# Cross-attention with packed bf16 terms: one queue and strided rows for the key transfers, and six batches in a turn of the loop

## The chip, the core and the metric

The kernel runs on one core of a Trainium2 chip. The metric is the device time of one execution in microseconds (us). The engines are TensorE (PE for its matmuls, PEld for its weight loads), VectorE (DVE), ScalarE (ACT), GpSimd (POOL) and SyncE (SP), which here only issues DMAs.

## The reference, cut to what matters

The reference is a chain of four transformer-like blocks over a batch of 32 with 100 query tokens of 128 channels each and a context of 1444 tokens. Three of the four blocks hold a cross-attention with 16 heads of 8 channels:

```python
q = (xq @ Wq + bq).reshape(B, 100, 16, 8)
kv = (ctx @ Wkv + bkv).reshape(B, 1444, 2, 16, 8)      # ctx as it is, or after a layer norm
scores = einsum('bqhd,bkhd->bhqk', q, k) / sqrt(8)
out = einsum('bhqk,bkhd->bqhd', softmax(scores, -1), v).reshape(B, 100, 128)
```

The first cross-attention takes the context as it is, the second takes a layer norm of it, the third a layer norm with scale and shift per batch.

## The kernel before, in words

The kernel is a row of stages, each with its own program for every engine and a barrier at both ends. The three cross-attention stages, `cross_attend`, take about 4.8 ms of the 7.4 ms between them. The change touches them alone.

**How a product is made.** The scores are wanted at float32 accuracy from bf16 products, so q and k are each cut into three bf16 parts (`qp`, `kp`), and six products of parts are summed (`TERMS = 6`, `K_PART`, `Q_PART`). With 8 channels a head that makes 48 rows of the contraction, plus two rows (`MROWS`) that carry minus the row maximum. A pair of heads stands in one tile `kx` (keys) and `qx` (queries): head a of the pair in rows 64a to 64a+63. The parts lie in a channel-major order (`PERM`: row 64a + 8d + pair), and DMAs inside SBUF bring part `K_PART[j]` into the rows of term j of `kx`. Before, term j has the rows 64a + 2 + 8j to 64a + 9 + 8j (`slot_rows(a, j)`), so each DMA (L920 on SP, L981 on POOL) reads 64 rows of `kp` and writes 8 rows of `kx`, each as 8 runs of 3072 bytes. There are twelve of 192 KB per batch: SP issues those of terms 0 and 1 (`SP_PACKS`), POOL the other eight, counted by a semaphore of their own, `rest_in`. The queries go the same way in twelve DMAs of 12.5 KB (L927), after two that clear the shift rows (L924).

**How a batch runs.** A period of a cross stage has 24 units u (12 chunks of 128 keys, two halves of the heads). TensorE computes in period b, unit by unit: the products for the maxima of batch b+1 (L1047), read by VectorE (L1234, a transposing maximum from PSUM); the scores of batch b, `LATE = 8` units later, so that the units 0 to 7 still belong to batch b-1 (L1091), read by ScalarE's exponentials (L1181); and the products of the exponentials with the values (L1103). Between them stand the value projection of batch b+2 at units 11 to 13 (L1078), the key projection of batch b+3 at units 21 to 23 (L1070) and, where the context is normalised, its transposes at units 18 to 20 (L1061). The row maxima of batch b are reduced (L1226) at the head of period b, turned at unit 1 (L1054), written to DRAM by SP (L906), and read back into the shift rows of `qx` by four DMAs (L911); `scores` at unit 8 waits for them.

**What orders the transfers.** Keys of batch b+3 are projected at the end of period b, so in period b POOL cuts those of p = b+2 (L987 to L992), then q. In period b SP waits for the scores of batch b-1 to be done with the tile (`score_ps`, after unit 7), issues its four key transfers, waits for the q parts, issues the two clearing and the twelve query transfers, and last the load of the context: `load_channels(b + 3)` (L897, L898) in the first stage, `load_tokens(b + 4)` (L890, L892) in the two with a norm. POOL waits for the same `score_ps` and issues its eight key transfers, then normalises (`normalise`, L953 to L965). TensorE waits for all of them at unit 0 of the next period (`packed_in`, `rest_in`), and POOL before it overwrites the parts.

**The loop.** `run` writes the periods -4 to 0 out, then a hardware loop (`Fori`, L863) whose body holds three periods, since all tiles come in threes, and then the last five. With 32 batches that is nine turns of three.

## Time and profile before

| | us |
|---|---|
| median of 3 runs | 7416.75 |
| lowest, highest of them | 7410.77, 7420.22 |
| the profiled execution, its own time | 7406.21 |
| its span, first to last instruction | 7404.4 |
| first cross stage, eight turns of its loop (24 batches) | 1195.8 |
| second, likewise | 1115.8 |
| third, likewise | 1139.2 |

The profile is of one execution. Its page gives the busy time of each engine and the span in 40 slices. The other views are: windows (busy time of each engine, granted TensorE clock and DMA share in a stretch), waits (who waited for whom, in total), the timeline (instructions in order of time, merged, with the idle time ahead of them and what ended it) and the DMA view (issues, sizes, time from issue to landing). "issue" as a cause means that an engine waited for nothing that the profile shows.

### The profile page before, as it was taken

The numbers are of one execution on the slowest core, as the hardware profiler recorded it, in microseconds if no ns is written. First come the engines' busy times: TensorE is split into PE (matmuls) and PEld (weight loads), VectorE is DVE, ScalarE is ACT, GpSimd is POOL, SyncE is SP. The second block draws the span as 40 slices with busy tenths as digits, with TensorE's granted clock in tenths as the row PEclk, the third lists the DMA queues.
The fourth block names the chain that finished last, engine by engine and source line by source line (L and its number), as shares of the span: only waits on it lengthen the run. The fifth ranks groups of instructions, "written<-read, shape, count | busy, mean of one in ns | idle before, by whom it ended". The sixth has DMA issues, their size and how long they took to land. (4 is left out here: it accounts for less than half of the span.)

```text
span 7404.4 us, 182234 instructions
## 1 busy us (share of the span) xinstructions
PE 4757.1 (64%) x65296; PEld 2934.4 (40%) x65296; DVE 3894.5 (53%) x7508; ACT 3077.4 (42%) x6506; POOL 2364.9 (32%) x3063
## 2 busy tenths in 40 slices
PE   3653666666665455477777776556676477776776
PEld 2322444444342232244444443245454244444443
DVE  2644555555552265466666764222223466666664
ACT  1211455445552121155555554223212255555554
POOL 1104333333320110555555550000000555555550
PEclk6556888888886555588888997667686688888988
DMA  1104544544430020455555541033300455444541
GB/s 30 36 7 60 74 66 66 73 68 67 70 52 4 10 40 8 63 73 74 71 73 75 78 70 19 1 80 99 89 0 1 65 72 74 74 70 72 74 72 28
DMA packets 424135, 406.24 MB, mean 55 GB/s; under 512 B 195636, under 2 KB 365492, under 8 KB 423192
## 3 DMA queue, kind: packets, MB, share of 16 engines
q1 hardware_dynamic: 362008, 244.96, 18.1%
q0 software_dynamic: 61440, 151.24, 16.4%
q8 instruction: 539, 8.83, 0.6%
q14 instruction: 148, 1.21, 0.1%
HBM read 131.28 MB, written 2.25 MB: 18 GB/s over the span
## 5 line engine op out<-in xcount | busy, mean ns | idle before, releaser
L1234 DVE TRANSPOSE_TENSOR_REDUCE cross_block_max<-cross_psum 128x25 f32<-128x800 f32 x2304 | 2280.1, 1004 | 1687.3 <-PE cross_psum L1047 1637.7
L1181 ACT ACTIVATE cross_prob<-cross_psum 128x400 f32<-128x400 f32 x4608 | 2066.1, 501 | 1179.3 <-PE cross_psum L1091 1138.4
L1103 PE MATMUL cross_psum<-cross_prob,cross_v_and_ones 128*32 128x200 f32 x18432 | 1163.6, 371 | 222.6 <-issue 152.6
L1091 PE MATMUL cross_psum<-cross_q_packed,cross_k_packed 64*128 64x100 bf16 x18432 | 872.1, 217 | 389.8 <-ACT cross_prob L1181 205.9
L1047 PE MATMUL cross_psum<-cross_q_packed,cross_k_packed 64*128 64x100 bf16 x18432 | 882.4, 219 | 344.1 <-issue 202.5
L1047 PEld LDWEIGHTS cross_psum<-cross_q_packed,cross_k_packed 64*128 64x128 bf16 x18432 | 526.7, 100 | 1019.4 <-issue 590.9
L987 POOL CAST cross_k_part<-cross_k_rest 128x512 bf16<-128x512 f32 x288 | 177.0, 615 | 1884.0 <-ACT cross_k_rest L1156 1643.9
L1091 PEld LDWEIGHTS cross_psum<-cross_q_packed,cross_k_packed 64*128 64x128 bf16 x18432 | 567.1, 100 | 522.6 <-ACT cross_prob L1181 341.8
L1103 PEld LDWEIGHTS cross_psum<-cross_prob,cross_v_and_ones 128*32 128x32 f32 x18432 | 522.1, 117 | 476.2 <-issue 181.0
L1070 PE MATMUL cross_psum<-cross_ctx_channels,cross_w 128*128 128x512 f32 x576 | 385.0, 755 | 296.2 <-DMA cross_ctx_channels<-in_ctx_t 225.5
L981 POOL DMA_DIRECT2D cross_k_packed<-cross_k_part x768 | 432.7, 570 | 174.8 <-issue 83.1
L1156 ACT ACTIVATE cross_k_rest<-cross_psum,bias_columns 128x512 f32<-128x512 f32 x288 | 198.0, 688 | 490.2 <-PE cross_psum L1070 490.2
L1078 PE MATMUL cross_psum<-cross_w,cross_ctx_channels 128*128 128x128 f32 x2304 | 360.4, 303 | 58.3 <-issue 33.5
L992 POOL TENSOR_TENSOR cross_k_part<-cross_k_rest,cross_k_part 128x512 bf16<-128x512 f32 x288 | 333.9, 1159 | 52.4 <-POOL cross_k_part L992 34.3
L989 POOL TENSOR_TENSOR cross_k_rest<-cross_k_rest,cross_k_part 128x512 f32<-128x512 f32 x288 | 333.3, 1157 | 52.3 <-POOL cross_k_part L990 34.8
L1078 PEld LDWEIGHTS cross_psum<-cross_w,cross_ctx_channels 128*128 128x128 f32 x2304 | 302.5, 204 | 117.1 <-issue 68.5
L1160 ACT ACTIVATE cross_v_and_ones<-cross_psum 128x512 f32<-128x512 f32 (+1 forms) x288 | 163.8, 569 | 333.2 <-PE cross_psum L1078 333.2
L716 ACT ACTIVATE self_prob<-self_psum 100x800 f32<-100x800 f32 x128 | 105.4, 836 | 459.8 <-PE self_psum L687 459.8
L1061 PE MATMUL cross_psum<-constants,cross_ctx_tokens 128*128 128x128 f32 x768 | 161.2, 346 | 204.5 <-POOL cross_ctx_tokens L965 177.2
L246 POOL MEMSET pre_ln_minus_half<- 100x4 f32 x4 | 0.4, 102 | 901.6 <-POOLq L131 901.6
L1378 PE MATMUL attend_psum<-attend_prob_turned,attend_ctx_tokens 121*128 121x100 f32 (+1 forms) x768 | 169.7, 418 | 155.7 <-DMA attend_ctx_tokens<-in_ctx_n 155.7
L1070 PEld LDWEIGHTS cross_psum<-cross_ctx_channels,cross_w 128*128 128x128 f32 x576 | 100.1, 218 | 380.5 <-issue 137.4
(209 smaller groups left out, 5842.1 us busy)
## 6 DMA issues: line engine op xcount, KB each, us to landing
cross_k_packed<-cross_k_part POOLq DMA_DIRECT2D x768, 192.0 KB, 12.5
cross_k_packed<-cross_k_part SPq DMA_DIRECT2D x384, 192.0 KB
cross_ctx_tokens<-in_ctx_n SPq DMA_DIRECT2D x64, 704.0 KB, 4.7
attend_ctx_channels<-in_ctx_t SPq DMA_DIRECT2D x32, 722.0 KB
cross_ctx_channels<-in_ctx_t SPq DMA_DIRECT2D x32, 704.0 KB, 7.0
attend_ctx_tokens<-in_ctx_n SPq DMA_DIRECT2D x32, 665.5 KB
cross_q_packed<-cross_q_part SPq DMA_DIRECT2D x1152, 12.5 KB
self_q_packed<-self_q_part SPq DMA_DIRECT2D x192, 50.0 KB
```

The lines of the kernel that those rows point to most:

```text
L981: pool.dma_start(kx[(r + 2) % 3][slot_rows(a, j), :, :], kp[K_PART[j]][a * SLOT:(a + 1) * SLOT, :]).then_inc(rest_in, 16)
L987: klink(pool.tensor_copy(kp[0][:, k], krest[:, k]))
L989: klink(pool.tensor_tensor(krest[:, k], krest[:, k], kp[0][:, k], ALU.subtract))
L992: klink(pool.tensor_tensor(kp[2][:, k], krest[:, k], kp[1][:, k], ALU.subtract))
L1047: mm = pe.matmul(flat[:, o:o + TOK], kx[rn][rows, pr, k0:k0 + P], qx[rn][rows, pr, :], start=True, stop=True, tile_position=(a * SLOT, 0))
L1070: pe.matmul(ps[:, bank_of("K", u, t, r), :], W[:, 0:P], xt[:, t * TBLK:(t + 1) * TBLK], start=True, stop=True).then_inc(k_ps, 1)
L1078: mm = pe.matmul(ps[:, bank, c * P:(c + 1) * P], xt[:, k0:k0 + P], W[:, P:2 * P], start=True, stop=True)
L1091: mm = pe.matmul(ps[:, bank_of("S", u, a, r), i // 2 * TOK:(i // 2 + 1) * TOK], kx[rs][rows, pr, k0:k0 + P], qx[rs][rows, pr, :], start=Tr ...
L1103: mm = pe.matmul(ps[32 * j:32 * j + 32, SUM, half_ * 2 * TOK:(half_ + 1) * 2 * TOK], v[rv][:, c0:c0 + 32], prob[:, k % PROBS, :, j * TOK:( ...
L1156: act.activation(krest[:, t * TBLK:(t + 1) * TBLK], ps[:, bank_of("K", u, t, r), :], ACT.Identity, bias=col(bk)).then_inc(k_ready, 1)
L1181: act.activation(prob[:, k % PROBS, a, :], ps[:, bank_of("S", u, a, r), 0:GT], ACT.Exp, scale=ISQ).then_inc(prob_ready, 1)
L1234: dve.tensor_reduce(bmax[:, u, :], flat[:, base:base + 2 * GT].rearrange("p (k i) -> p k i", i=32), AX.X, ALU.max, apply_transpose=True).t ...
```

## The change

In the three cross stages:

- The rows of a term are strided: term j takes the rows j, j+8, ..., j+120 (`term_rows`), both heads of the pair at once; the shift rows are 6, 7, 70 and 71 (`shift_row`). One DMA then carries a whole term: it reads all 128 rows of a part and writes 16 rows of the tile. Six key transfers of 384 KB take the place of twelve of 192 KB, six query transfers of 25 KB that of twelve, and two shift transfers that of four.
- All key transfers are issued by SP, each as soon as its own part is cut (3, 9 or 12 steps of `kparts_ready`). POOL issues none, and `rest_in` and its waits are gone.
- In the first stage SP issues the context load between the key and the query transfers, not after them.
- The body of the loop holds six periods in place of three: four turns in place of nine, and eight periods in place of five written out behind them.

```diff
-            NPACK = (2 + 2 * TERMS + 2 * 2) * 16
-            NREST = 2 * (TERMS - 2) * 16
+            NPACK = (MROWS + 2 * TERMS) * 16
+            NSHIN = MROWS * 16
-            SP_PACKS = (0, 1)
+            def term_rows(j):
+                return slice(j, P, DH)
+            def shift_row(h):
+                return slice(TERMS + h, P, SLOT)
@@ run
-                    loops = (NB - 5) // 3
+                    loops = (NB - 5) // 6
                     with body.eng.Fori(0, loops) as i:
-                        for r in range(3):
-                            body(3 * i + (1 + r), (1 + r) % 3)
-                    for b in range(1 + 3 * loops, NB + 1):
+                        for r in range(6):
+                            body(6 * i + (1 + r), (1 + r) % 3)
+                    for b in range(1 + 6 * loops, NB + 1):
                         body(b, b % 3)
@@ sync, period
-                                for a in range(2):
-                                    for f in range(NHALF):
-                                        g0 = (NHALF * f + a) * GT
-                                        sp.dma_start(qx[r][a * SLOT:a * SLOT + MROWS, COLT * f:COLT * (f + 1), :],
-                                                     mflat[:, g0:g0 + GT].rearrange("h (p q) -> h p q", q=TOK)).then_inc(shift_in, 16)
+                                for h in range(MROWS):
+                                    sp.dma_start(qx[r][shift_row(h), :, :].rearrange("a (f p) q -> a f (p q)", f=NHALF),
+                                                 mflat[h, :].rearrange("(f a g) -> a f g", f=NHALF, a=2)).then_inc(shift_in, 16)
                             if prep:
                                 sp.wait_ge(score_ps, at(b * NU))
-                                sp.wait_ge(kparts_ready, at(p * NKPART + 3))
-                                sp.sem_inc(passed, 1)
-                                for j in SP_PACKS:
-                                    for a in range(2):
-                                        sp.dma_start(kx[rp][slot_rows(a, j), :, :],
-                                                     kp[K_PART[j]][a * SLOT:(a + 1) * SLOT, :]).then_inc(packed_in, 16)
+                                for j in range(TERMS):
+                                    sp.wait_ge(kparts_ready, at(p * NKPART + (3, 9, 12)[K_PART[j]]))
+                                    sp.sem_inc(passed, 1)
+                                    sp.dma_start(kx[rp][term_rows(j), :, :], kp[K_PART[j]][:, :]).then_inc(packed_in, 16)
+                            if soon and not normed:
+                                load_channels(b + 3)
+                            if prep:
                                 sp.wait_ge(qparts_ready, at((p + 1) * NQPART))
-                                for a in range(2):
-                                    sp.dma_start(qx[rp][a * SLOT:a * SLOT + MROWS, :, :], zeros[:, :, :]).then_inc(packed_in, 16)
-                                for a in range(2):
-                                    for j in range(TERMS):
-                                        sp.dma_start(qx[rp][slot_rows(a, j), :, :],
-                                                     qp[Q_PART[j]][a * SLOT:(a + 1) * SLOT, :]).then_inc(packed_in, 16)
+                                for h in range(MROWS):
+                                    sp.dma_start(qx[rp][shift_row(h), :, :], zeros[:, :, :]).then_inc(packed_in, 16)
+                                for j in range(TERMS):
+                                    sp.dma_start(qx[rp][term_rows(j), :, :], qp[Q_PART[j]][:, :]).then_inc(packed_in, 16)
                             if load and normed:
                                 load_tokens(b + 4)
-                            elif soon and not normed:
-                                load_channels(b + 3)
@@ gpsimd, period
-                                pool.wait_ge(rest_in, rest_before + p * NREST)
-                                def pack(j):
-                                    for a in range(2):
-                                        pool.dma_start(kx[(r + 2) % 3][slot_rows(a, j), :, :],
-                                                       kp[K_PART[j]][a * SLOT:(a + 1) * SLOT, :]).then_inc(rest_in, 16)
...
-                                pool.wait_ge(score_ps, at(b * NU))
-                                pool.sem_inc(passed, 1)
-                                for j in range(len(SP_PACKS), TERMS):
-                                    pack(j)
@@ tensor, maxima
                                     pe.wait_ge(packed_in, at((n + 1) * NPACK))
-                                    pe.wait_ge(rest_in, rest_before + (n + 1) * NREST)
```

## Rows read from the trace of the kernel before

**Rows 1.** The page: busy time, and the costliest groups of the cross stages.
```profile
PE 4757.1 (64%) x65296; PEld 2934.4 (40%) x65296; DVE 3894.5 (53%) x7508; ACT 3077.4 (42%) x6506; POOL 2364.9 (32%) x3063
q8 instruction: 539, 8.83, 0.6%
L1234 DVE TRANSPOSE_TENSOR_REDUCE cross_block_max<-cross_psum 128x25 f32<-128x800 f32 x2304 | 2280.1, 1004 | 1687.3 <-PE cross_psum L1047 1637.7
```

**Rows 2.** Windows: eight loop turns of each cross stage; then two batches, second stage.
```profile
core 0: us, PE busy (x) PEld busy (x) DVE busy (x) ACT busy (x) POOL busy (x), PEclk, DMA share, GB/s
878.80:2074.60 1195.80, 806.01 (x14576) 487.68 (x14572) 678.28 (x841) 600.75 (x1321) 393.06 (x576) 0.84 0.48 69
3286.90:4402.70 1115.80, 813.86 (x14864) 507.64 (x14862) 767.71 (x1441) 635.93 (x1393) 603.39 (x768) 0.90 0.51 74
6049.80:7189.00 1139.20, 816.78 (x14860) 509.54 (x14864) 765.07 (x1441) 647.66 (x1393) 603.73 (x768) 0.89 0.49 72
...
3808.80:3848.60 39.80, 31.44 (x619) 19.49 (x613) 31.97 (x60) 26.35 (x59) 23.73 (x31) 1.00 0.60 85
3562.20:3616.10 53.90, 37.70 (x629) 23.18 (x631) 32.52 (x61) 26.61 (x59) 26.87 (x35) 0.81 0.46 65
```

**Rows 3.** PE's waits in the loop of the first stage (total us, times, longest).
```profile
PE cross_psum L1070 <- DMA cross_ctx_channels<-in_ctx_t: 115.8, 21, 8.8
...
PE cross_psum L1047 <- issue: 92.3, 22, 10.3
...
PE cross_psum L1103 <- issue: 43.7, 15, 8.2
...
PE cross_psum L1091 <- issue: 19.3, 8, 3.8
```

**Rows 4.** The same in the loop of the second stage.
```profile
PE cross_psum L1091 <- issue: 49.2, 12, 8.8
PE cross_psum L1103 <- issue: 39.1, 11, 8.3
...
PE cross_psum L1047 <- issue: 28.0, 8, 3.9
...
PE cross_psum L1061 <- POOL cross_ctx_tokens L965: 22.5, 4, 11.2
```

**Rows 5.** The same in the loop of the third stage.
```profile
PE cross_psum L1091 <- issue: 57.4, 16, 9.4
PE cross_psum L1047 <- issue: 55.0, 15, 7.3
PE cross_psum L1103 <- issue: 44.5, 8, 7.8
...
PE cross_psum L1061 <- POOL cross_ctx_tokens L965: 21.5, 2, 10.8
```

**Rows 6.** Timeline of PE, end of a turn, first stage (start, us, what, idle before).
```profile
1032.45 0.89 PE L1103 MATMUL cross_psum<-cross_prob,cross_v_and_ones 128*32 128x200 f32 x16
1036.57 0.52 PE L1047 MATMUL cross_psum<-cross_q_packed,cross_k_packed 64*128 64x100 bf16 x8 [3.23 <-issue]
```

**Rows 7.** Timeline of PE inside a period, second stage.
```profile
3455.43 0.53 PE L1103 MATMUL cross_psum<-cross_prob,cross_v_and_ones 128*32 128x200 f32 x5
3463.03 1.54 PE L1103 MATMUL cross_psum<-cross_prob,cross_v_and_ones 128*32 128x200 f32 x11 [7.06 <-issue]
```

**Rows 8.** Timeline of SP over one period of the first stage.
```profile
1040.30 0.32 SPq L906 DMA_DIRECT2D cross_shift_flat<-cross_shift_parts  x1
1041.63 1.14 SPq L911 DMA_DIRECT2D cross_q_packed<-cross_shift_flat  x4
1046.50 5.06 SPq L920 DMA_DIRECT2D cross_k_packed<-cross_k_part  x4
1051.71 2.58 SPq L924 DMA_DIRECT2D cross_q_packed<-cross_zeros  x2
1054.33 11.82 SPq L927 DMA_DIRECT2D cross_q_packed<-cross_q_part  x12
1066.53 0.37 SPq L897 DMA_DIRECT2D cross_ctx_channels<-in_ctx_t  x1
```

**Rows 9.** Windows: SP's key transfers alone; with POOL's; the span's first batches.
```profile
3487.00:3491.00 4.00, 3.38 (x72) 2.50 (x70) 4.00 (x15) 2.79 (x7) 2.39 (x7) 1.00 0.44 79
3492.00:3503.00 11.00, 7.22 (x136) 4.98 (x136) 9.92 (x18) 5.30 (x13) 10.34 (x13) 1.00 1.05 122
...
556.00:700.00 144.00, 46.66 (x387) 25.42 (x389) 55.00 (x42) 12.94 (x24) 63.87 (x77) 0.56 0.38 57
```

**Rows 10.** The packed keys' tile: issue of a transfer, ns min/median/max, by POOL and SP.
```profile
L981 POOL DMA_DIRECT2D cross_k_packed<-cross_k_part x768: 562/562/749, 612.7 to 7249.8; - x192
L920 SPq DMA_DIRECT2D cross_k_packed<-cross_k_part x384: 608/676/2327, 599.6 to 7244.3; - x192
```

**Rows 11.** Timelines of POOL and DVE around the same turn of the loop.
```profile
1042.76 1.16 POOL L992 TENSOR_TENSOR cross_k_part<-cross_k_rest,cross_k_part 128x512 bf16<-128x512 f32 x1 [0.18 <-POOL cross_k_part L992]
1045.63 0.38 POOL L496 TENSOR_TENSOR cross_q_part<-cross_q_rest,cross_q_part 128x100 bf16<-128x100 f32 x1 [0.18 <-POOL cross_q_part L495]
...
1033.44 1.23 DVE L1226 TENSOR_REDUCE cross_chunk_max<-cross_block_max 128x50 f32<-128x600 f32 x1
```

**Rows 12.** The DMA view: a load of 704 KB and its median time to landing.
```profile
cross_ctx_channels<-in_ctx_t SPq DMA_DIRECT2D x32, 704.0 KB, 7.0
```

More of the change, by code:

```diff
@@ L98, in build @@
         ctx_in = top.enter_context(nc.semaphore("ctx_in"))
-        rest_in = top.enter_context(nc.semaphore("rest_in"))
         ident = K[:, CONST["ident"][0]:CONST["ident"][1]]
@@ L772, in cross_attend @@
             NCTX = 32
-            NPACK = (2 + 2 * TERMS + 2 * 2) * 16
-            NREST = 2 * (TERMS - 2) * 16
-            loads_before, rest_before = nth * NB * NCTX, nth * NB * NREST
+            NPACK = (MROWS + 2 * TERMS) * 16
+            NSHIN = MROWS * 16
+            loads_before = nth * NB * NCTX
             BANK0, NRING, SUM = 4, 3, 7
@@ L816, in cross_attend @@
                 prob = st.sb("prob", [P, PROBS, 2, GT])
-                zeros = st.sb("zeros", [MROWS, PAIRS, TOK], BF16)
+                zeros = st.sb("zeros", [2, PAIRS, TOK], BF16)
                 bmax = st.sb("block_max", [P, NU, NBLK])
@@ L1083, in scores @@
                                 if us == 0:
-                                    pe.wait_ge(shift_in, at((b + 1) * 64))
+                                    pe.wait_ge(shift_in, at((b + 1) * NSHIN))
                                 bank_empty("S", u, 0, b)
```

2 lines of the change are left out of this document (1 added, 1 removed).

## The prediction

> **What bounds the kernel now.** I read the page first. No engine is near full in it: PE has 64%, DVE 53% [rows 1]. The costliest group is DVE's maximum L1234, but its idle time is nearly all spent waiting for PE, so PE sets the pace and the question is what holds PE. The windows answer it in part [rows 2]. A batch takes 1195.8/24 = 49.8 us in the first cross stage, 46.5 in the second and 47.5 in the third. Yet single batches of the second run in 39.8 us at a granted clock of 1.00, others in 53.9 us at 0.81, with the same work (619 and 629 matmuls). So 7 to 10 us of a batch are stops, and the clock that falls after them.
>
> The waits name the stops. In the loop of the first stage PE waits 115.8 us in all for the context load and 155.3 us (92.3 + 43.7 + 19.3) for "issue", nothing that the profile shows [rows 3]. The second stage has 116.3 us of "issue" and 22.5 us of waiting for POOL's norm [rows 4], the third 156.9 and 21.5 [rows 5]. The timeline shows two kinds of "issue". One stands at the turn of the loop: 3.23 us, after which eight L1047 matmuls take 0.52 us [rows 6]; the second stage has eight of them in 28.0 us [rows 4], 3.5 us each. The other stops PE in the middle of a group of sixteen like matmuls that wait for no semaphore: 7.06 us [rows 7]. I read both as missing instructions. The page has 539 fetches of 16 KB (8.83 MB / 539) for 130,592 matmuls and weight loads, 242 of these to a fetch [rows 1]. A batch has 1232 [rows 2], so 5.1 fetches, one in 7.8 us of an undisturbed batch. The stop of rows 7 lies where the key transfers fill the DMA engines, as one in the window of 122 GB/s and a share of 1.05 would [rows 9]; my inference is that the fetch queues behind them.
>
> **The change part by part.** All sums are against the profiled execution, 7406.2 us, 0.14% under the median 7416.75. I count 29 full batches a stage, and a us of stop as 1.15 us of time: the clock costs something on top. The two batches of the second stage differ by 14.1 us [rows 2]; the stage mean of 46.5 lies 6.7 over the clean batch, with stops of (116.3 + 22.5)/24 = 5.8 us, a ratio of 1.15.
>
> *Fewer turns.* Eight taken turns a stage become three (the last falls through), 24 become 9. At 3.3 us each a stage's batch loses 8 x 3.3/24 = 1.1 us now and 0.4 after: 0.7 saved in every stage.
>
> *Key transfers.* Twelve DMAs of 8 written rows become six of 16, same 2304 KB. While SP's run alone, the DMA share is 0.44 at 79 GB/s; with POOL's beside them it is 1.05 at 122 GB/s [rows 9]. So a transfer with 8 rows keeps about half the engines busy, and two queues together give 1.5 times the rate of one, not twice. Now 2304 KB take 2.36 MB / 0.115 = 21 us (between 30 at 79 GB/s and 19 at 122). After, one queue should use all sixteen engines: at best 2 x 79 = 158 GB/s, 15 us; at worst the 79 GB/s of one queue, 30 us. I take 15, because the rows written are spread over the whole tile instead of eight neighbours. The Trainium skill, "DMA: Bandwidth & Descriptors", section "Why a DMA increments its semaphore by 16 and not by 1", says that a DMA runs on the largest number of engines up to 16 that divides the slowest dimension on both sides; that would be 8 now and 16 after, and the share of 0.44 agrees. By that rule the time is the forecast, without it the 7130 of the rival below.
>
> *What it does to the stops inside a period.* They are, a batch: first stage (155.3 - 26.4)/24 = 5.4 us, second (116.3 - 28.0)/24 = 3.7, third (156.9 - 26.4)/24 = 5.4. A fetch has 7.8 us until PE runs dry, so a stop of 6 us is a fetch that took about 14. If that follows the time the transfers fill the engines, 14 x 15/21 = 10, and 2.2 us are left. I keep 2.0, 1.5 and 2.0 and so save 3.4, 2.2 and 3.4 us. Bounds: all saved, or nothing.
>
> *SP's queue.* An uncongested issue takes 0.61 us [rows 10]. After `score_ps`, 13 us into the period (1046.5 against L1226 at 1033.4) [rows 8, 11], come 6 key issues, 8 clearing and query issues in place of 14, and the load. Now all this lasts from 1046.5 to 1067 [rows 8]; after, 6 x 0.61 = 4 us and 8 x 0.61 = 5 us, up to 15 if the ring is full. The new waits for the parts cost nothing: the last key part is cut at 1043.9 and the last q part at 1046.0 [rows 11], just before `score_ps`; if PE gets faster this cover of 2.6 us thins, and the cost is at most its overrun. The moved load waits for the value projection (unit 13, about 22 us into a period of 38); queued behind it are the query transfers, which then issue from 22 to 28 us and are wanted at 38. Two shift issues instead of four save 0.6 us off the path (units 1 to 8 cover it).
>
> *The load in the first stage.* It was issued at 1066.5, 33 us into the period [rows 8], and PE waited 115.8/24 = 4.8 us a batch for it [rows 3]. It now goes out near 22 to 25 us, lands 7 us later (its median [rows 12]) and is wanted at unit 21, 33 us. I leave 0.5 us and save 4.3.
>
> *POOL* loses eight issues of 0.56 us [rows 10], 4.5 us a batch, so the norm starts earlier: of (22.5 and 21.5)/24 = 0.9 us I save 0.5.
>
> *Longer body.* VectorE passes the turn with no gap: L1226 starts at 1033.44 [rows 11]. The Trainium skill, "Runtime: NRT & Kernel Launch", section "Instruction fetch mechanics", says that an engine holds two blocks of instructions and that a taken branch to code outside them stops it for a fetch, which speaks for fewer turns but against a longer body on the engines that now pass freely. If VectorE stopped like PE, 3.2 us [rows 6], its 1.23 us reduction would end at 1033.4 + 3.2 + 1.2 = 1037.8, and PE, itself back at 1036.6, would wait about 1 us: nine turns, 9 us. I take 5.
>
> *First batches.* The 144 us before the first full period have a clock of 0.56 and wait for transfers in turn [rows 9]. Shorter key transfers and the earlier load should give some 20 us in the first stage and 8 in each of the others; bounds 0 and 60. I take 35.
>
> Sum: first stage 0.7 + 3.4 + 4.3 = 8.4 us, second 0.7 + 2.2 + 0.5 = 3.4, third 0.7 + 3.4 + 0.5 = 4.6; together 16.4 x 29 x 1.15 = 547. With 35 and minus 5: 577. 7406 - 577 = 6829; I say 6830.
>
> **The rivals.** *A, the stops inside a period vanish*: another 5.5 x 29 x 1.15 = 183 us, 6650. For it: shorter transfers may fall wholly within the 7.8 us of slack. Against: sixteen engines are loaded now, so no fetch can pass on an idle one.
> *B, they stay*: 9.0 x 29 x 1.15 = 300 less, 7130. This is also about where it ends if the change does not do what it says, that is if a 16-row transfer still runs on half the engines: 30 us of key transfers, the rest of the gain from the turns and the load. For it: two queues gave only 1.5 times one [rows 9], so something other than engines limits too.
> *C, slower*: the single queue becomes the bound. TensorE waits at unit 0 for all packed rows. A period then lasts 13 us (until `score_ps`) + the key transfers + 5 us. It decides when the sum passes the present mean of 3450.8/72 = 47.9 us, at transfers of 30 us, 79 GB/s, the very rate of one queue now. At 70 GB/s (34 us) a period is 52 us, and 4 x 87 = 350 us are lost: 7750. Against: that rate came with half the engines.
>
> **How the numbers follow.** Forecast, 6830: 0.60. A: 0.16. B: 0.18, of which 0.01 ends within 0.2%. C: 0.06, of which 0.02 within 0.2%. The range goes from below A's 6650 to B's 7130, 6600 to 7130. A measurement of this kernel can tell about 0.2% from no change. Faster by more 0.93, within 0.03, slower 0.04.
>
> **What would show it.** The waits for "issue" at L1047 in the second stage should be three of 3.5 us in the loop; the wait of L1070 for the context load in the first stage should nearly go; "issue" waits inside a period should be 1 to 3 us, not 6 to 8. With the key transfers alone in flight the DMA share should be near 1 and the rate near 150 GB/s. I am wrong if a wait of L1047 for the packed rows appears, if the share stays near 0.5, or if the stops inside a period keep their length.

## The result, and the profile after

The changed kernel takes 6635.0 us, the median of 4 runs (6628.5 to 6643.7); the kernel before takes 7418.2 (7410.8 to 7420.2). The ratio is 0.895, with a 95% interval of 0.893 to 0.896, a gain of 783 us where 577 were forecast. The profiled execution has 6628.5 us of its own and a span of 6626.7, which is 777.7 us less than before.

I read the page first. The lines answer to [rows 1] and [rows 12]; L1226 is the L1234 of before, and each line number of the cross stages has moved by a few.

```profile
PE 4553.9 (69%) x65296; PEld 2841.1 (43%) x65296; DVE 3889.8 (59%) x7508; ACT 3072.4 (46%) x6506; POOL 1932.3 (29%) x2295
...
q8 instruction: 521, 8.54, 0.6%
q14 instruction: 257, 2.11, 0.1%
...
L1226 DVE TRANSPOSE_TENSOR_REDUCE cross_block_max<-cross_psum 128x25 f32<-128x800 f32 x2304 | 2276.0, 1003 | 889.4 <-PE cross_psum L1039 841.4
...
cross_ctx_channels<-in_ctx_t SPq DMA_DIRECT2D x32, 704.0 KB, 6.0
```

Two numbers matter. VectorE's maximum still costs 1003 ns, but its wait for PE has halved, from 1637.7 to 841.4 us. And PE is busy 203 us less (4757.1 to 4553.9) with the same 65,296 matmuls: that is TensorE's clock, not work. POOL lost 768 instructions and 433 us, which is its 768 key transfers of 562 ns [rows 10].

The windows show where the time went. I cut each cross stage from its first reduction of the maxima (L1226 before, L1218 after) to its last, 31 batches with the same matmuls on both sides. First the kernel before (length, then busy time of each engine, granted clock, DMA share, GB/s), then the changed one.

```profile
core 0: us, PE busy (x) PEld busy (x) DVE busy (x) ACT busy (x) POOL busy (x), PEclk, DMA share, GB/s
686.00:2195.90 1509.90, 1016.50 (x18621) 619.14 (x18625) 871.29 (x1080) 762.83 (x1678) 489.55 (x718) 0.84 0.48 68
3103.50:4514.20 1410.70, 1028.94 (x18969) 644.26 (x18973) 980.65 (x1805) 805.14 (x1765) 743.75 (x950) 0.90 0.50 72
5863.50:7306.40 1442.90, 1037.09 (x18969) 649.38 (x18973) 976.32 (x1804) 820.04 (x1766) 744.08 (x949) 0.89 0.48 70
```

```profile
657.50:1802.60 1145.10, 921.89 (x18621) 580.93 (x18625) 869.98 (x1079) 759.98 (x1678) 355.58 (x477) 0.96 0.40 89
2701.40:3923.80 1222.40, 976.71 (x18969) 617.73 (x18973) 974.66 (x1804) 803.36 (x1765) 608.06 (x709) 0.96 0.39 83
5268.50:6528.60 1260.10, 977.01 (x18969) 618.71 (x18973) 978.27 (x1804) 819.73 (x1766) 608.64 (x709) 0.96 0.38 80
...
3021.40:3059.60 38.20, 31.16 (x625) 19.73 (x623) 31.75 (x61) 26.39 (x59) 20.57 (x25) 1.00 0.40 89
...
1083.00:1091.00 8.00, 6.97 (x121) 5.18 (x114) 6.35 (x10) 5.64 (x14) 0.51 (x2) 1.00 1.04 221
```

The stages give 364.8, 188.3 and 182.8 us, 736 of the 778. In them PE is busy 94.6, 52.2 and 60.1 us less, 207 in all, while the granted clock rises from 0.84 to 0.90 up to 0.96. The other 529 us are time in which PE stood idle. The rest, 42 us, lies ahead of the first reductions of the three stages: these start at 686.0, 3103.5 and 5863.5 before, at 657.5, 2701.4 and 5268.5 after, so the stretches ahead of them are 28.5, 8.8 and 4.6 us shorter. The last two rows are an undisturbed batch of the second stage, 38.2 us long at a granted clock of 1.00 (the level of 2.4 GHz), and a stretch in which the key transfers fill all sixteen engines at 221 GB/s.

The waits of PE tell what is left. These are 18 batches of each stage in the loop: the first (915.3 to 1601.0), then the second (2979.4 to 3705.1), then the third (5549.1 to 6310.2).

```profile
PE cross_psum L1039 <- issue: 27.6, 13, 3.6
PE cross_psum L1095 <- issue: 19.8, 9, 2.7
...
PE cross_psum L1083 <- issue: 1.9, 3, 0.6
...
PE cross_psum L1039 <- issue: 24.8, 10, 3.9
...
PE cross_psum L1083 <- issue: 12.7, 9, 2.7
...
PE cross_psum L1039 <- issue: 51.2, 21, 4.5
...
PE cross_psum L1083 <- issue: 7.4, 5, 2.2
```

On the lines that [rows 3 to 5] show, a batch now loses (27.6 + 19.8 + 1.9)/18 = 2.7, 2.1 and 3.3 us to "issue", where it lost 6.5, 4.8 and 6.5. The longest is 4.5 us; it was 10.3. The wait for the context load (4.8 us a batch) and that for POOL's norm (0.9) no longer appear in these stretches.

The timelines show a turn of the longer body in the third stage, PE's rows and then VectorE's, to be compared with [rows 6, 11].

```profile
5549.00 0.89 PE L1095 MATMUL cross_psum<-cross_prob,cross_v_and_ones 128*32 128x200 f32 x16
5553.89 0.35 PE L1039 MATMUL cross_psum<-cross_q_packed,cross_k_packed 64*128 64x100 bf16 x7 [4.01 <-issue]
5556.91 0.24 PE L1039 MATMUL cross_psum<-cross_q_packed,cross_k_packed 64*128 64x100 bf16 x1 [2.67 <-issue]
```

```profile
5553.06 1.24 DVE L1218 TENSOR_REDUCE cross_chunk_max<-cross_block_max 128x50 f32<-128x600 f32 x1 [3.12 <-issue]
```

VectorE, which passed the turn of the short body with no gap, now stops for 3.12 us at it. The small instruction queue agrees: 257 fetches in place of the 148 on the page of before. SP's timeline over a period of the first stage answers to [rows 8].

```profile
1075.08 0.32 SPq L914 DMA_DIRECT2D cross_shift_flat<-cross_shift_parts  x1
1076.39 1.09 SPq L917 DMA_DIRECT2D cross_q_packed<-cross_shift_flat  x2
1080.74 5.79 SPq L925 DMA_DIRECT2D cross_k_packed<-cross_k_part  x6
1089.96 0.34 SPq L905 DMA_DIRECT2D cross_ctx_channels<-in_ctx_t  x1
```

The load is out 14.9 us after the shift rows (1089.96 - 1075.08), where it was 26.2 us behind them. The six key issues take 5.79 us, 0.97 each. From its first to its last packet, a batch's key transfers take 12.3 us (median over the batches) where they took 24.9.

That "issue" stands for missing instructions was an inference of the prediction; the packets of the trace bear it out. Between the first and last reductions of the three stages, the kernel before has 119 stops of over 1.5 us put down to "issue". Within 115 of them a packet of 16 KB of the instruction queue ends, and PE goes on 1.3 to 2.1 us after that end (5th to 95th percentile). The changed kernel has 53 such stops, 51 with such an end inside, and PE goes on 1.3 to 1.7 us after it. At evenly spaced moments of the same stretches of the kernel before, the last such packet lies 4.4 us back in the median.

### The profile page after: what moved, and what is told of

Read it like the earlier page. It is cut to its first block and busy times, and to the rows that moved or that the text cites. A ratio compares the mean times of both kernels' runs of the same rounds, so it can differ in the third digit from the quotient of the medians.

```text
span 6626.7 us, 179348 instructions
## 1 busy us (share of the span) xinstructions
PE 4553.9 (69%) x65296; PEld 2841.1 (43%) x65296; DVE 3889.8 (59%) x7508; ACT 3072.4 (46%) x6506; POOL 1932.3 (29%) x2295
## 5 line engine op out<-in xcount | busy, mean ns | idle before, releaser
L1226 DVE TRANSPOSE_TENSOR_REDUCE cross_block_max<-cross_psum 128x25 f32<-128x800 f32 x2304 | 2276.0, 1003 | 889.4 <-PE cross_psum L1039 841.4
L1095 PE MATMUL cross_psum<-cross_prob,cross_v_and_ones 128*32 128x200 f32 x18432 | 1087.0, 355 | 87.7 <-ACT cross_prob L1173 38.3
L1039 PE MATMUL cross_psum<-cross_q_packed,cross_k_packed 64*128 64x100 bf16 x18432 | 855.8, 213 | 274.7 <-DVE cross_block_max L1226 145.0
L1083 PE MATMUL cross_psum<-cross_q_packed,cross_k_packed 64*128 64x100 bf16 x18432 | 836.0, 210 | 260.7 <-ACT cross_prob L1173 201.8
L1039 PEld LDWEIGHTS cross_psum<-cross_q_packed,cross_k_packed 64*128 64x128 bf16 x18432 | 508.5, 97 | 893.0 <-DVE cross_block_max L1226 442.3
L1083 PEld LDWEIGHTS cross_psum<-cross_q_packed,cross_k_packed 64*128 64x128 bf16 x18432 | 542.5, 97 | 398.5 <-ACT cross_prob L1173 335.7
L1095 PEld LDWEIGHTS cross_psum<-cross_prob,cross_v_and_ones 128*32 128x32 f32 x18432 | 501.7, 113 | 305.8 <-ACT cross_prob L1173 52.1
L1062 PE MATMUL cross_psum<-cross_ctx_channels,cross_w 128*128 128x512 f32 x576 | 351.3, 694 | 115.8 <-DMA cross_ctx_channels<-in_ctx_t 49.3
L987 POOL TENSOR_TENSOR cross_k_rest<-cross_k_rest,cross_k_part 128x512 f32<-128x512 f32 x288 | 333.6, 1158 | 52.2 <-POOL cross_k_part L988 34.8
L1070 PEld LDWEIGHTS cross_psum<-cross_w,cross_ctx_channels 128*128 128x128 f32 x2304 | 295.8, 200 | 89.5 <-ACT cross_v_and_ones L1152 42.7
L957 POOL TENSOR_TENSOR cross_rstd<-cross_var_eps,cross_minus_half 128x12 f32<-128x12 f32 x64 | 145.2, 2268 | 381.7 <-DVE cross_var_eps L1210 381.4
L1053 PE MATMUL cross_psum<-constants,cross_ctx_tokens 128*128 128x128 f32 x768 | 138.1, 307 | 152.0 <-POOL cross_ctx_tokens L969 117.3
L666 PE MATMUL self_psum<-self_k_packed,self_q_packed 128*100 128x100 bf16 x1024 | 118.4, 292 | 166.1 <-DVE self_minus_max L725 84.2
```

The lines of the kernel that those rows point to most:

```text
L987: klink(pool.tensor_tensor(krest[:, k], krest[:, k], kp[0][:, k], ALU.subtract))
L1039: mm = pe.matmul(flat[:, o:o + TOK], kx[rn][rows, pr, k0:k0 + P], qx[rn][rows, pr, :], start=True, stop=True, tile_position=(a * SLOT, 0))
L1062: pe.matmul(ps[:, bank_of("K", u, t, r), :], W[:, 0:P], xt[:, t * TBLK:(t + 1) * TBLK], start=True, stop=True).then_inc(k_ps, 1)
L1070: mm = pe.matmul(ps[:, bank, c * P:(c + 1) * P], xt[:, k0:k0 + P], W[:, P:2 * P], start=True, stop=True)
L1083: mm = pe.matmul(ps[:, bank_of("S", u, a, r), i // 2 * TOK:(i // 2 + 1) * TOK], kx[rs][rows, pr, k0:k0 + P], qx[rs][rows, pr, :], start=Tr ...
L1095: mm = pe.matmul(ps[32 * j:32 * j + 32, SUM, half_ * 2 * TOK:(half_ + 1) * 2 * TOK], v[rv][:, c0:c0 + 32], prob[:, k % PROBS, :, j * TOK:( ...
```

## The experiments

Twelve kernels beside the two, each measured together with the kernel before; they are told in the order of the questions. The theory after the result: the time went from the key transfers, which crowded in eight neighbouring rows of the tile; shorter ones hold up fewer fetches of instructions, and the context load too. The rivals: the number of queues, the place of the load, the length of the body, or the number of engines as such.

| kernel | us, median | ratio to before, 95% |
|---|---|---|
| changed | 6635 | 0.893 to 0.896 |
| changed, three batches a turn | 6680 | 0.899 to 0.902 |
| before, six batches a turn | 7362 | 0.991 to 0.994 |
| changed, rows of before | 7198 | 0.968 to 0.971 |
| changed, two queues | 6635 | 0.892 to 0.896 |
| changed, 16 neighbouring rows | 7430 | 1.000 to 1.003 |
| before, a quarter of the key bytes | 6568 | 0.885 to 0.888 |
| changed, load last | 6638 | 0.894 to 0.897 |
| before, load early | 7348 | 0.990 to 0.994 |
| changed, no loop | 6427 | 0.863 to 0.867 |
| changed, 8 rows, every fourth | 6568 | 0.882 to 0.887 |
| the same, all keys on POOL | 6603 | 0.886 to 0.892 |
| 8 rows, every fourth, no loop | 6487 | 0.873 to 0.876 |

### The loop's body, in both kernels

```diff
-                    loops = (NB - 5) // 6
+                    loops = (NB - 5) // 3
```

> The changed kernel, with three batches in a turn instead of six; all else as changed. Theory T (the gain comes from the shorter time that the key transfers fill the DMA engines, and the loop edit adds only the turns): 15 more taken turns of 3.3 us times 1.15, so 57 us more than 6635, about 6692. But with three batches VectorE passes the turn freely again, where the changed kernel shows it stopped for 3.1 us in the third stage, and there a turn stops TensorE for 4.0 + 2.7 us; if that comes from the long body, 9 turns get cheaper and the time is 6665 to 6680. Rival L (the loop edit carries much of the gain): 6750 or more.

The opposite edit, six in place of three, in the kernel before:

> The kernel before, with only the loop edit: six batches in a turn. Theory T: 15 turns of 3.3 to 3.5 us times 1.15 less, minus some 5 us for VectorE's stop at the turn: 7418 - 52 = 7365. Rival L: below 7250. If the long body costs as much as the turns save, 7400 to 7430.

The changed kernel takes 6680 us with three batches a turn, so its longer body is worth 45 us; in the kernel before it is worth 54 (7415.9 to 7362.3 in that run). The part stands by itself, is nearly the same in both, and is some 6% of the gain. VectorE's new stop at the turn is contained in these numbers: they are what is left after it.

### The rows and the queues

The first kernel has the changed loop, the one queue and the early load, with the rows of before (and so also the twelve key, twelve query and four shift transfers of before):

```diff
-    sp.dma_start(kx[rp][term_rows(j), :, :], kp[K_PART[j]][:, :])
+    for a in range(2):
+        sp.dma_start(kx[rp][slot_rows(a, j), :, :], kp[K_PART[j]][a * SLOT:(a + 1) * SLOT, :])
```

> The changed kernel with the old rows: SP issues all twelve key transfers of 8 neighbouring rows and 192 KB, then the load, then twelve query transfers; six batches in a turn. Theory T: one queue at the rate of SP's transfers alone, 79 to 95 GB/s, so 25 to 30 us of key transfers in each batch; stops inside a period of 5 us and more stay, and a first-stage load that queues behind them; about 7100 to 7300. Rival Q (what counted was to take the keys off POOL's queue, not the rows): 6635 to 6750.

The second has the strided rows with the transfers of terms 2 to 5 on POOL again:

```diff
@@ sync
-                                for j in range(TERMS):
...
+                                for j in SP_PACKS:
@@ gpsimd
+                                for j in range(len(SP_PACKS), TERMS):
+                                    pool.dma_start(kx[(r + 2) % 3][term_rows(j), :, :], kp[K_PART[j]][:, :]).then_inc(rest_in, 16)
```

> The changed kernel with two queues: SP issues the strided key transfers of terms 0 and 1, POOL those of terms 2 to 5, after its q parts. Theory T: the rows decide, the transfers take 12 to 15 us, and the time is 6635 to 6700 (POOL pays four issues of 0.56 us a batch, off the path). Rival Q: the two queues hold each other and the instruction fetches up, 6850 or more.

With the old rows the kernel takes 7198 us, 563 more than the changed one; with two queues it takes 6635, the same. So with the rest of the change in place the rows are worth most of the gain, and the number of queues, with these rows, nothing. (The old rows gain 220 us on the kernel before. If the parts add up, 54 go with the loop and 70 with the load's place, by the runs on each, and some 96 are left for one queue in place of two; that was not run alone.) In the first kernel the key transfers last 26.3 us, on a share of the engines that stays near 0.64 with all else, and PE's longest waits in its first stage (900 to 1600) are again for the context load. First a window over the key transfers, then the wait:

```profile
1041.00:1060.00 19.00, 15.76 (x304) 11.01 (x304) 14.34 (x20) 12.31 (x29) 0.00 (x0) 0.91 0.64 112
```

```profile
PE cross_psum L1068 <- DMA cross_ctx_channels<-in_ctx_t: 124.0, 14, 13.7
```

The waits between the first and the last reduction of each stage say more of what the old rows cost here: the load in the first (682.1 to 2204.8), and in the second (3104 to 4428.7) and third (5773.4 to 7106.1) a wait of the maxima for the packed rows.

```profile
PE cross_psum L1068 <- DMA cross_ctx_channels<-in_ctx_t: 271.9, 27, 13.8
...
PE cross_psum L1045 <- DMA cross_q_packed<-cross_q_part: 57.2, 18, 7.6
...
PE cross_psum L1045 <- DMA cross_q_packed<-cross_q_part: 45.7, 18, 6.6
```

The changed kernel has none of these waits. PE's "issue" in the three stages is 233 us here, 184 in the changed kernel and 556 in the one before. So with one queue the old rows cost little in stops for "issue"; they cost 375 us of late load and late packed rows, and a slower clock: PE is busy 3001 us in the three stages where the changed kernel has 2876.

### How many rows, or how far apart

Two things differ between the old rows and the new: 16 rows in place of 8 in a transfer (and so six transfers in place of twelve), and a spread over the tile in place of neighbours. This kernel has 16 neighbouring rows. Its keys are not where the products want them, so its output is not the reference's; the instructions and bytes are the same.

```diff
+            def near_rows(j):
+                return slice((8, 24, 40, 72, 88, 104)[j], (8, 24, 40, 72, 88, 104)[j] + 16)
-    sp.dma_start(kx[rp][term_rows(j), :, :], kp[K_PART[j]][:, :])
+    sp.dma_start(kx[rp][near_rows(j), :, :], kp[K_PART[j]][:, :])
```

> The changed kernel, with each key transfer of 384 KB writing sixteen neighbouring rows (8 to 23, 24 to 39, 40 to 55, 72 to 87, 88 to 103, 104 to 119) instead of every eighth; queries stay where they are, so the products are of other rows and the output is not the reference's. It asks what of the row change counts: sixteen rows in one DMA, or their spread. Theory K (the number of rows, and so of engines, decides): transfers of 12 to 15 us, 6635 to 6700. Rival S (the spread decides, neighbours crowd one part of the memory): transfers of 20 us and more, 6850 to 7200.

It takes 7430 us, the time of the kernel before and more than either side of the expectation had. The window, beside the one of 221 GB/s above, shows all engines full at half the rate:

```profile
1051.00:1068.00 17.00, 9.72 (x183) 6.86 (x182) 10.53 (x15) 8.68 (x20) 1.14 (x4) 0.86 1.07 121
```

A batch's key transfers last 21.2 us. So 16 rows put all sixteen engines to work but don't give the rate: a packet of 3072 bytes takes 0.46 us (median) where the changed kernel has 0.25. Why neighbouring rows slow the engines down is not shown. There is no wait for the load, but PE's "issue" is back; this is the third stage (5818.4 to 7332.5):

```profile
PE cross_psum L1043 <- issue: 176.3, 29, 10.1
```

The counterpart writes 8 rows in each of twelve transfers, every fourth row, which are again half the engines (its shift rows move to 34, 35, 98 and 99, and its query transfers are twelve):

```diff
-            def term_rows(j):
-                return slice(j, P, DH)
+            def term_rows(a, j):
+                at0 = a * SLOT + 32 * (j // 4) + j % 4
+                return slice(at0, at0 + 29, 4)
```

> The changed kernel with another spread of the rows: term j of each half has every fourth row (64a + 32*(j//4) + j%4, +4, ..., +28), shift rows 34, 35, 98, 99; twelve key transfers of 8 rows and 192 KB and twelve query transfers, all on SP. A transfer of 8 rows may use only half the engines, but no two of its rows lie within four of each other. Theory E (engines decide, 16 rows are needed): 20 to 26 us of key transfers, 6950 to 7250. Theory P (a transfer's rate is set by how many written rows fall into one group of four neighbouring rows, as e5 suggests; here one each): 12 to 14 us with 8 engines, and 6600 to 6700; SP issues 12 more DMAs of 0.6 us, off the path.

```profile
1081.00:1092.00 11.00, 9.82 (x204) 7.21 (x202) 9.03 (x13) 7.92 (x20) 1.39 (x5) 1.00 0.48 157
```

It takes 6568 us, 67 less than the changed kernel. The share is 0.48, yet the rate is 157 GB/s and the transfers last 14.7 us. Half the engines with spread rows beat all sixteen with neighbouring ones (121 GB/s). The closest pair is this kernel and the one with the old rows: both write 8 rows in each of twelve transfers from one queue, and they take 14.7 and 26.3 us. So the spread sets the rate, and neither the number of rows nor that of transfers does. And the two fast kernels differ in the other sense: the longer window, 14.7 against 12.3 us, goes with the shorter time. The difference stands in the second and third stage, whose mean batch goes from 40.1 and 41.6 us to 39.0 and 39.8 (periods 1 to 26, from reduction to reduction), with 37.7 against 37.6 in the first. There "issue" is 35 us less as well (29 against 64), but a wait of 31.8 us for the context load has come. In the second stage (2900 to 3600) PE's wait for "issue" at the maxima is 11.6 us here and 20.6 in the changed kernel:

```profile
PE cross_psum L1043 <- issue: 11.6, 4, 3.6
```

The old rows tell the same: 26.3 us on half the engines take 7198 us, 21.2 us on all of them 7430. Side by side, with "issue" as PE's total between the first and last reductions of the three stages:

| kernel | key transfers, us a batch | share of the engines | PE's "issue", us | time, us |
|---|---|---|---|---|
| before | 24.9 | 1.05 | 556 | 7418 |
| 16 neighbouring rows | 21.2 | 1.07 | 826 | 7430 |
| rows of before, one queue | 26.3 | 0.64 | 233 | 7198 |
| changed | 12.3 | 1.04 | 184 | 6635 |
| 8 rows, every fourth | 14.7 | 0.48 | 64 | 6568 |

The stops for "issue" go with the time in which all engines are full, and are few where the transfers leave engines alone, however long these take. The length of the transfers costs in another way, by the late load and the late packed rows.

The same rows with all key transfers issued by POOL:

> As e10, but all twelve key transfers are issued by POOL (0.56 us each, 6.7 us a batch), whose transfers do not all take the same half of the engines. If theory P holds and both halves of the engines work, the transfers take 7 to 10 us a batch, bounded by POOL's issues, and TensorE's stops inside a period shrink further: 6550 to 6620. If POOL's queue adds its own stops: 6650 to 6750; in the stages with a norm POOL's later normalise may hold the transposes.

It takes 6603 us, 35 more than with SP's queue. POOL's queue is no help here: PE's transposes wait 29.4 and 17.4 us in the second and third stage for POOL's norm, which now stands behind the twelve issues; with SP's queue there is no such wait.

### Do the stops follow the key transfers?

The kernel before, with a quarter of the columns in each key transfer, so that most keys of the tile are stale and the output is not the reference's:

```diff
-    sp.dma_start(kx[rp][slot_rows(a, j), :, :], kp[K_PART[j]][a * SLOT:(a + 1) * SLOT, :])
+    sp.dma_start(kx[rp][slot_rows(a, j), :, 0:KW // 4], kp[K_PART[j]][a * SLOT:(a + 1) * SLOT, 0:KW // 4])
```

> The kernel before, with every key transfer cut to a quarter of its columns (same twelve DMAs, same queues and waits, 48 KB each); three quarters of the packed keys keep old values, so the output is not the reference's. Theory T (TensorE's stops inside a period are instruction fetches that queue behind the key transfers' bytes): the stops inside a period go, the waits for the context load shrink to under 1 us a batch, the turns stay; 6650 to 6750. Rival N (the stops come from something else in the code, such as the number of DMA issues or semaphores): the waits for issue inside a period stay at 4 to 5 us a batch, 7100 or more.

It takes 6568 us, 850 under the kernel before and 82 under the expected range, with that kernel's instructions, loop, queues and place of the load. PE's "issue" in its first stage (670.8 to 1769.3):

```profile
PE cross_psum L1047 <- issue: 25.4, 8, 3.5
PE cross_psum L1091 <- issue: 7.0, 8, 1.9
```

The eight waits at L1047, 3.2 us each, are as many as the turns of the loop; of all "issue" in the three stages 89 us are left of 556, and of the 146.6 us of waiting for the load 2.1. All that the change gained, and a little more, can be had by moving fewer bytes; PE's "issue" inside a period and its wait for the load are consequences of the key transfers.

### The place of the context load

Back to the end of SP's period in the changed kernel, and forward in the kernel before:

```diff
-                            if soon and not normed:
-                                load_channels(b + 3)
...
+                            elif soon and not normed:
+                                load_channels(b + 3)
```

> The changed kernel with the context load of the first stage issued after the query transfers again, as before the change. It prices the move of the load. By my prediction's step the load's place gave 4.3 us a batch; but with six query issues of 0.6 us and a ring that is empty by then, the load goes out only 5 us later and lands before unit 21: 6635 to 6660. Rival M (the place of the load was what removed the 115.8 us of waiting): 100 us more, about 6740.

> The kernel before, with only the load moved ahead of the query transfers in the first stage. If the load waits for its place in SP's list: up to 115 us x 1.1 less, 7290. If it waits behind the key transfers in the rings whatever its place: 7380 to 7420; and the query transfers, now behind the load, may hold TensorE at unit 0, up to 50 us more.

In the changed kernel the place is worth nothing (6638 against 6635). In the kernel before it is worth 70 us (7418 to 7348), between the two cases of the expectation: there PE's wait for the load falls from 115.8 us to 51.1 in the waits from 878 to 2074.

```profile
PE cross_psum L1072 <- DMA cross_ctx_channels<-in_ctx_t: 51.1, 19, 3.9
```

### No loop

All 37 periods of a cross stage written out:

```diff
-                    for b in range(-4, 1):
-                        body(b, b % 3)
-                    loops = (NB - 5) // 6
-                    with body.eng.Fori(0, loops) as i:
...
+                    for b in range(-4, NB + 1):
+                        body(b, b % 3)
```

> The changed kernel with no loop in the cross stages: all 37 periods of a stage are written out, so that no turn is taken at all. Theory T (a taken turn stops TensorE for 3.3 us, in the third stage 4.0 + 2.7): 3 x 3.3 + 3 x 3.3 + 3 x 6.7 = 40 us of stops, times 1.1 or so: 6635 - 45 = 6590. Rival O (written-out code costs more fetches elsewhere and gives it back): 6625 to 6660.

It takes 6427 us, 208 less than the changed kernel and 163 less than I had expected. This is the fastest version of all. First lines of its page, then the waits of PE for "issue" in its first stage (900 to 1600):

```profile
span 6425.4 us, 167057 instructions
...
PE 4475.3 (70%) x65296; PEld 2806.1 (44%) x65296; DVE 3895.3 (61%) x7508; ACT 3069.6 (48%) x6506; POOL 1929.9 (30%) x2295
...
q8 instruction: 482, 7.90, 0.6%
q14 instruction: 182, 1.49, 0.1%
```

```profile
PE cross_psum L1033 <- issue: 2.3, 2, 2.0
PE cross_psum L1089 <- issue: 1.0, 3, 0.6
PE cross_psum L1077 <- issue: 0.7, 2, 0.4
```

There are 12,291 fewer instructions than the 179,348 of the changed kernel's page, with the same matmuls. In the loop each wait goes by a register: six batches on TensorE carry some 390 + 220 instructions of register arithmetic that the written-out periods don't have. The stops are gone with the turns, also those inside a period: 4.0 us of "issue" in some 20 batches. What the register instructions cost by themselves is small. The median batch of the second stage takes 37.9 us, the shortest in the changed loop 38.2 (above); in the third they are 38.3 and 38.2. So nearly all the 208 us are stops and the clock that they cost. Why writing the periods out takes the stops inside a period too, when the fetches fall by only a thirteenth (521 to 482), these runs don't tell.

### The two together

The rows of every fourth with the periods written out:

> The two versions that beat the changed kernel, put together: each key transfer writes 8 rows of the tile, every fourth one (twelve transfers of 192 KB, as in the run that took 6568), and all 37 periods of a cross stage are written out in place of a loop (as in the run that took 6427). Both theories agree that it isn't slower than 6427. If the every-fourth rows gained their 67 us by leaving half of the DMA engines to the fetches of instructions, little of it is left to gain here: with the periods written out the stops inside a batch are already 0.1 us in the first stage and 1.1 in the others, so at most (0.1 + 1.1 + 1.1) x 29 x 1.15 = 77 us can go, and I expect a fifth to a half of that, 6390 to 6415. If the 67 us came from something that has nothing to do with the stops, the two gains add: 6427 - 67 = 6360. With longer issue on SP (twelve key and twelve query transfers at 0.6 to 1 us) a cost of some us in the first stage would show as waits for packed rows.

It takes 6487 us, slower than the 6427 of the loopless kernel alone and outside both expectations. The windows from first to last reduction of the three stages, first without the loop, then with both edits; behind them, of the kernel with both edits, a wait of PE in the first stage (900 to 1600) and two rows of SP's timeline:

```profile
658.10:1723.30 1065.20, 890.88 (x18621) 568.70 (x18625) 867.66 (x1079) 759.55 (x1678) 355.93 (x477) 0.99 0.43 95
2630.10:3800.30 1170.20, 950.61 (x18969) 605.46 (x18973) 980.73 (x1803) 802.46 (x1765) 606.77 (x709) 0.99 0.40 86
5143.20:6325.10 1181.90, 952.67 (x18969) 606.73 (x18973) 980.22 (x1803) 818.18 (x1766) 606.89 (x709) 0.99 0.40 85
```

```profile
660.50:1789.80 1129.30, 911.33 (x18621) 574.54 (x18625) 871.61 (x1079) 760.45 (x1678) 354.89 (x477) 0.97 0.30 90
2689.30:3858.60 1169.30, 950.03 (x18969) 605.28 (x18973) 979.93 (x1803) 802.06 (x1765) 605.91 (x710) 0.99 0.28 86
5207.40:6385.90 1178.50, 948.51 (x18969) 604.83 (x18973) 979.92 (x1803) 817.40 (x1766) 605.70 (x709) 0.99 0.28 86
```

```profile
PE cross_psum L1060 <- DMA cross_ctx_channels<-in_ctx_t: 31.7, 18, 2.8
```

```profile
1041.80 12.01 SPq L920 DMA_DIRECT2D cross_k_packed<-cross_k_part  x12
1053.94 1.15 SPq L899 DMA_DIRECT2D cross_ctx_channels<-in_ctx_t  x1
```

In the second and third stage the two kernels are equal within 4 us. So the free engines bring nothing once there are no stops to shorten, and the 67 us in the loop were stops. The first stage is 64 us longer, and there is a wait that the loopless kernel doesn't have: 31.7 us for the context load in the 19 batches of 900 to 1600, by PE, and the two rows of SP show what is ahead of the load, twelve key issues of 12.01 us where the changed kernel has six of 5.79. The wait accounts for 1.7 us a batch of the 2.1 (64/31). With the same twelve issues the looped kernel waits for the load too (31.8 us, above). I had named SP's queue as the place of a cost, but expected waits for packed rows. That the twelve issues make the load late is read from these rows and was not tried by itself.

## Why the prediction was right or wrong

**The bound and the waits it named: right.** PE set the pace and its stops were the price, and the stops put down to "issue" were missing instructions, as inferred. By the terms of the sum a batch would save 8.4, 3.4 and 4.6 us of stop. Measured on the same lines: the first stage (6.5 + 4.8) - 2.7 = 8.6, the second (4.8 + 0.9) - 2.1 = 3.6, the third (6.5 + 0.9) - 3.3 = 4.1. That is 16.3, where the sum had 16.4. Some of this agreement is luck, as the terms below show.

**The step that failed is the factor of 1.15.** The stages saved 736 us for 16.3 x 31 = 505 us of stop, a factor of 1.46. Nearly all of the surplus is the clock: PE was busy 207 us less, 0.41 a us of stop, where the factor gave it 0.15 (24 us are left for other waits). I had taken it from one batch of 39.8 us at a granted clock of 1.00 [rows 2], held to be free of stops. It was not; these are PE's waits in it (3808.8 to 3848.6):

```profile
PE cross_psum L1103 <- issue: 1.2, 1, 1.2
...
PE cross_psum L1091 <- issue: 0.6, 1, 0.6
```

An undisturbed batch takes 38.2 us. With it the same division gives (46.5 - 38.2)/5.8 = 1.43. The rows at hand would have shown the same another way: PE was busy 813.9/24 = 33.9 us in a mean batch and 31.4 in the clean one [rows 2], 2.5 us of clock for 5.8 us of stop. This term alone is 16.4 x 29 x (1.46 - 1.15) = 147 of the 201 us between 577 and 778. Another 16.3 x 2 x 1.46 = 48 come from counting 31 batches and not 29.

**Fewer turns: right in kind, somewhat too large.** 0.7 us a batch and 5 us against it came to 65 us; the runs give 45 and 54. VectorE stops at the turn of the longer body for 3.12 us, as the bound of 3.2 had it; in the first stage (900 to 1600) it has three such stops, 8.5 us, and none in the changed kernel with three batches a turn. The Trainium skill, "Runtime: NRT & Kernel Launch", section "Instruction fetch mechanics", says that a taken branch to code outside an engine's two blocks stops it for a fetch; this trace agrees with VectorE's 3.12 us. The section also says that kernels prefer full unrolling where possible, and the loopless kernel bears the advice out by 208 us; but the nine taken turns that it avoids were priced at 45 us, so the taken branch is the reason for a part alone. The marker in the second stage was wrong: three waits of 3.5 us at L1039 were to be left in the loop, and there are ten, of 24.8 us, since stops inside a period now also fall on that line.

**Key transfers: right in direction, undersized, and incomplete in the reason.** 15 us at 158 GB/s were expected, 12.3 us came, 2.36 MB / 12.3 = 192 GB/s. Twice the engines was the reason for the number. The share of the engines did go to 1.04, and it is 0.48 where 8 rows are written; the rule of the Trainium skill on how many engines a DMA takes ("DMA: Bandwidth & Descriptors", "Why a DMA increments its semaphore by 16 and not by 1") agrees with both. But the rate is not the engines': 16 neighbouring rows on all of them move 121 GB/s, 8 spread ones on half of them 157. The half sentence on rows "spread over the whole tile" named the main cause.

**Stops inside a period: near in size, by a rule that does not hold.** 2.0, 1.5 and 2.0 us were to stay beside 0.4 at the turns, 2.4, 1.9 and 2.4 in all; 2.7, 2.1 and 3.3 did. But the rule had a late fetch shrink with the time that the transfers fill the engines, and that time shrank further than forecast: 14 x 12.3/21 = 8.2 us, which leaves 0.4 beyond the 7.8 of slack, not 2. Transfers shorter than expected and stops longer than the rule has them for such transfers made up for each other. That is luck.

**The load in the first stage: right in size, wrong in cause.** The 4.3 us were put down to its earlier place. It went out 19 us into the period (median), before the 22 to 25 worked out, and landed in 6.0. But with it last again the changed kernel is no slower. Shorter key transfers had already brought it in time; the place by itself was worth 70 us, and only in the kernel before, and with it but with the old rows on one queue PE still waited 271.9 us. Counting it beside the key transfers, rather than as their consequence, made no error in the sum because nothing else claimed those microseconds.

**POOL and the first batches: nearly right.** The wait for the norm went wholly (0.9 us a batch, 0.5 forecast). The stretches ahead of the first reductions gave 42 us, 35 forecast.

**The rivals.** A, 6650, is where the time ended, but not by its mechanism: the stops inside a period are still there. That mechanism exists, and the loopless kernel has it in the first stage. B's clause on what limits beside the engines was well founded: with 16 neighbouring rows the stops stay and the time is 7430. Its other clause, one queue on half the engines, is close to the kernel with the old rows: 26.3 us of key transfers and 7198, where B had 30 and 7130. C did not come in the changed kernel: no wait of PE for the packed rows stands among the waits, and one queue does as well as two. Its mechanism exists with the old rows, 57.2 and 45.7 us of waiting for the packed rows; its sum there would be 13 + 26.3 + 5 = 44 us, and the mean batches of the second and third stage take 42.7 and 43.0.

## What to carry to other kernels

Before you count the queues or engines of a DMA inside SBUF, look at which rows it writes: the same bytes took 12.3 us into 16 rows eight apart and 21.2 us into 16 neighbours, and loads and fetches of instructions came late by it. Look at the share of the engines too: transfers that left half of them alone cost few stops for fetches. When you price stops, take the clock's share from PE's busy time for the same matmuls at both levels, and not from one batch that looks clean. And try the loop written out before tuning its body: here 45 us came from doubling the body, and 208 more from having none.

## What was unexpected of the hardware

- Neighbouring rows: at a share of the engines of 1.07 the rate was 121 GB/s, with spread rows 221 at 1.04, and 157 at 0.48.
- Transfers on all engines cost more stops than somewhat longer ones on half: 6635 us at 12.3 us a batch, 6568 at 14.7. Once the stops are gone nothing is left to gain, and the twelve issues that make the context load late cost 60 us, 6427 against 6487.
- Written-out periods stop almost nowhere: 4.0 us of "issue" in some 20 batches against 49.3 in 18, though the fetches fell only from 521 to 482. The cause is open.
- The issues of a batch's key transfers cost SP 0.97 us each for 16 rows and 1.0 for 8, where the shortest and the median of [rows 10] are 0.61 and 0.68.
